# Scan stage: four of sixteen second-half products by GpSimd, with the chain operations placed anew

**Trace summary.** How to read it: one execution, slowest core, us unless ns; L and a number is a source line. 1 busy time by engine, 2 the same in 40 slices (tenths; PEclk the granted TensorE clock), 3 DMA queues, 4 the chain that set the end, 5 groups by cost and what they waited for, 6 DMA issues and landing times. The chain is left out here.

```text
span 5236.7 us, 109508 instructions
## 1 busy us (share of the span) xinstructions
PE 4593.2 (88%) x30645; PEld 2840.0 (54%) x30645; DVE 4222.8 (81%) x10008; ACT 3597.4 (69%) x6866; POOL 1873.5 (36%) x1093
## 2 busy tenths in 40 slices
PE   8899999899999899999999997688888878788886
PEld 8766666566666566666666664233333333333332
DVE  3378878778788677887787884599999999999997
ACT  2267777677777677777677775677767767767664
POOL 3211111011011011110110110677877777777775
PEclk9899999999999899999999998799999999999999
DMA  7243344333444344443334441577778777777776
GB/s 250 63 61 52 51 55 56 53 52 51 55 56 56 48 52 55 56 55 47 53 51 54 56 56 22 171 262 260 263 262 264 260 251 260 267 260 260 258 261 216
DMA packets 387203, 692.21 MB, mean 132 GB/s; under 512 B 49755, under 2 KB 253188, under 8 KB 384260
## 3 DMA queue, kind: packets, MB, share of 16 engines
q1 hardware_dynamic: 386948, 689.39, 52.9%
HBM read 523.03 MB, written 11.26 MB: 102 GB/s over the span
## 5 line engine op out<-in xcount | busy, mean ns | idle before, releaser
L1272 POOL TENSOR_TENSOR arena<-arena 128x916 f32<-128x916 f32 x512 | 1085.0, 2141 | 167.0 <-DVE ps L1601 117.1
L1601 DVE TENSOR_TENSOR_SCAN ps<-ps,arena 128x458 f32<-128x458 f32 x1024 | 1080.9, 1100 | 51.0 <-POOL arena L1272 30.4
L940 DVE TENSOR_REDUCE arena<-ps 128x2 f32<-128x394 f32 (+1 forms) x2048 | 1056.8, 556 | 59.5 <-PE ps L729 52.3
L625 POOL TENSOR_SCALAR arena<-arena 128x788 bf16<-128x788 f32 x128 | 108.8, 850 | 2602.4 <-DVE arena L915 2602.4
L835 ACT ACTIVATE arena<-ps 128x394 f32<-128x394 f32 (+1 forms) x2048 | 901.0, 492 | 118.8 <-PE ps L750 105.9
L1523 ACT ACTIVATE ps<-arena 128x456 f32<-128x456 f32 x1024 | 644.3, 642 | 445.6 <-DVE ps L1601 445.1
L748 PE MATMUL ps<-arena 96*128 96x197 bf16 (+1 forms) x4096 | 805.5, 252 | 51.5 <-DVE arena L955 35.1
L750 PE MATMUL ps<-arena 128*128 128x197 bf16 (+1 forms) x4096 | 801.0, 250 | 0.0
L1399 PE MATMUL ps<-arena,ident 128*128 128x458 f32 x1024 | 529.8, 600 | 218.8 <-DVE arena L1610 216.6
L1610 DVE TENSOR_TENSOR arena<-ps,arena 128x458 f32<-128x458 f32 x1024 | 590.1, 617 | 0.0
L729 PE MATMUL ps<-arena 96*128 96x197 bf16 (+1 forms) x4096 | 538.0, 252 | 7.6 <-DMA arena<-arena 5.7
(11 more groups left out here) (230 smaller groups left out, 7949.6 us busy)
## 6 DMA issues: line engine op xcount, KB each, us to landing
arena<-rows_bc SPq DMA_DIRECT2D x1024, 458.0 KB, 4.9
arena<-arena SPq DMA_DIRECT2D x1536, 98.5 KB, 4.2
arena<-in_x SPq DMA_DIRECT2D x21, 1764.0 KB
out<-arena SPq DMA_DIRECT2D x32, 128.0 KB
rows_bc<-arena SPq DMA_DIRECT2D x64, 57.2 KB
out<-arena SPq DMA_DIRECT2D x32, 101.0 KB
arena<-in_txt SPq DMA_DIRECT2D x32, 32.0 KB, 4.8
arena<-in_L_tok_qkv_w SPq DMA_DIRECT2D x4, 192.0 KB
```

What stands on the lines that cost most here:

```text
L940: dve.tensor_reduce(negmax[0:KT[t], ap, t, 2 * j:2 * j + 2], ps[0:KT[t], j, 0:2 * NT].rearrange("p (b n) -> p b n", b=2), AX.X, ALU.max, n ...
L1272: pool.tensor_tensor(flat(inp[:, n % DEEP]), flat(du[:, par]), bcrep[:, n % RING, 0], ALU.mult).then_inc(sems["m_inp"], 1)
L1601: dve.tensor_tensor_scan(ps[:, 2 + k, 0:S2], ps[:, k, 0:S2], inp[:, n % DEEP, k], 0.0, ALU.mult, ALU.add).then_inc(sems["m_scan"], 1)
```

**Starting point.**

| | before |
|---|---|
| median of 3 runs | 5240.63 us (5232.13 to 5243.64) |
| profiled execution: its time, its span | 5238.44 us, 5236.7 us |
| VectorE (DVE) busy | 4222.8 us, 81% of the span |
| TensorE (PE) busy | 4593.2 us, 88% |
| ScalarE (ACT) busy | 3597.4 us, 69% |
| GpSimd (POOL) busy | 1873.5 us, 36% |
| scans, L1601, x1024 | 1080.9 us busy, 1100 ns each |
| products, L1610, x1024 | 590.1 us busy |
| GpSimd's input products, L1272, x512 | 1085.0 us busy, 2141 ns each |

**Task.**

```
h = concatenate([tok(x), txt], axis=1)
h = h + attn(layernorm(h))       # the layer below
h = h + ffn(layernorm(h))

def _ssm(u, W_x, W_dt, b_dt, A_log, D):          # run forward and on the flipped sequence
    A = -exp(A_log)
    dt, B, C = split(u @ W_x, [DT_RANK, DT_RANK + D_STATE], axis=-1)     # D_STATE = 16
    delta = softplus(dt @ W_dt + b_dt)
    dA = exp(delta[..., None] * A)
    dBx = delta[..., None] * B[:, :, None, :] * u[..., None]
    hs = scan(h = a * h + bx)                     # over the sequence
    return einsum('sbdn,bsn->bsd', hs, C) + u * D
```

**Modification.** In steps 4, 7, 13 and 14 of each unit the second half's scan is written to `prod` in SBUF, and GpSimd multiplies it there by the row of C, right behind its input product of the same step; VectorE does the first half's product alone. TensorE adds that second half up one step later. Waits and counts follow. GpSimd gets two new chain places, `su_hold` and `sd_hold`, at which it waits for VectorE's error operation. `BETWEEN` is filled anew.

```diff
@@ -1042,9 +1042,27 @@
             W[n_] = 2 if n_[:2] == "xz" else 1
         for n_ in ("dt_mm", "dt_out", "sp_exp", "sp_one", "sp_ln", "sp_err", "sp_cor"):
             W[n_] = 2
-        for n_ in "m_inp m_decay m_scan m_prod m_sum".split():
+        SHARED = (4, 7, 13, 14)
+        for n_ in "m_inp m_decay m_scan m_prod m_shared m_sum".split():
             sem(n_)
-            W[n_] = 2 * NS if n_ in ("m_decay", "m_scan", "m_prod") else NS
+            W[n_] = 2 * NS if n_ in ("m_decay", "m_scan") else NS
+        W["m_prod"], W["m_shared"] = 2 * NS - len(SHARED), len(SHARED)
+
+        def nth_prod(n, k):
+
+            if n < 0:
+                return nth_prod(n + NS, k) - W["m_prod"]
+            return 2 * n + k - sum(1 for s_ in SHARED if s_ < n or (s_ == n and k == 1))
+
+        def nth_shared(n):
+
+            if n < 0:
+                return nth_shared(n + NS) - W["m_shared"]
+            return sum(1 for s_ in SHARED if s_ <= n) - 1
+
+        def slot_free(n):
+
+            return n - DEEP + (1 if (n - DEEP) % NS in SHARED else 0)
         s_bout = [sem("s_bout0"), sem("s_bout1")]
         s_brep = [sem(f"s_brep{i}") for i in range(RING)]
         s_crep = [sem(f"s_crep{i}") for i in range(RING)]
@@ -1054,26 +1072,26 @@

         NORMS = ("load", "n_sq", "n_var", "n_rs", "n_norm", "txt", "n_txt", "n_bias", "k_center", "k_sq", "k_var",
                  "k_rs", "k_norm", "k_res", "k_rs2", "k_yn")
-        CONV = ("xz0", "cv0", "xz1", "cv1", "su_exp", "su_ln", "su_err", "su_cor")
+        CONV = ("xz0", "cv0", "xz1", "cv1", "su_exp", "su_ln", "su_err", "su_hold", "su_cor")
         INNER = ("su3", "dt", "cvd", "dbc", "dbc_cp", "spill", "xz2", "z_tanh", "z_half", "z_gate", "sd_exp",
-                 "sd_ln", "sd_err", "sd_cor", "sd3", "du")
+                 "sd_ln", "sd_err", "sd_hold", "sd_cor", "sd3", "du")
         POST = ("gate", "f_center", "f_sq", "f_var", "f_rs", "f_norm", "f_1", "f_gelu", "f_2", "f_add", "f_T", "f_cp", "store0", "store1")
-        BETWEEN = (("k_yn", "gate", "su3", "n_sq"),
-                   ("k_res", "f_center"),
-                   ("load", "f_sq", "f_var", "f_rs"),
-                   ("dt", "cvd", "f_norm"),
-                   ("dbc", "dbc_cp", "n_var", "n_rs"),
-                   ("spill", "xz2", "f_1", "sd_exp"),
-                   ("n_norm", "f_gelu", "z_tanh", "tables", "sd_err"),
-                   ("txt", "z_half", "sd_ln", "sd_cor", "f_2"),
-                   ("n_txt", "n_bias", "f_add", "z_gate", "sd3"),
-                   ("f_T", "xz0", "du"),
-                   ("xz1", "f_cp", "cv0"),
-                   ("k_center", "store0", "cv1"),
-                   ("k_sq",),
-                   ("k_var", "su_exp", "store1"),
-                   ("su_ln", "k_rs", "su_err"),
-                   ("su_cor", "k_rs2", "k_norm"))
+        BETWEEN = (("k_yn", "gate", "n_sq", "f_center", "su3"),
+                   ("f_sq", "f_var"),
+                   ("load", "f_rs"),
+                   ("dt", "cvd"),
+                   ("k_res", "dbc", "dbc_cp", "n_var", "f_norm", "n_rs"),
+                   ("spill", "sd_exp", "f_1"),
+                   ("xz2", "n_norm", "txt", "sd_err", "f_gelu", "sd_hold", "z_tanh", "tables"),
+                   ("sd_ln", "z_half", "f_2", "n_bias", "n_txt", "sd_cor"),
+                   ("sd3", "f_add", "z_gate"),
+                   ("xz0", "xz1", "f_T"),
+                   ("du", "cv0"),
+                   ("cv1",),
+                   ("f_cp",),
+                   ("k_center", "k_sq", "k_var", "store0", "su_exp"),
+                   ("k_rs", "su_ln", "su_err"),
+                   ("k_norm", "store1", "su_hold", "k_rs2", "su_cor"))
         OFFSET = {**{c: 3 for c in NORMS}, **{c: 2 for c in CONV}, **{c: 1 for c in INNER}, **{c: -1 for c in POST}}
         OFFSET["k_res"] = OFFSET["k_yn"] = 2
         assert TAPS == 4 and NS == len(BETWEEN)
@@ -1096,6 +1114,8 @@
                         yield name, 0, n + far
                     elif inner:
                         yield name, 1, n + far - NS
+                    if name == "ahead" and n in SHARED:
+                        yield "shared", 0, n
                 if n > 0 or post:
                     yield ("sum", 0, n - 1) if n > 0 else ("sum", -1, NS - 1)
                 for c in BETWEEN[n]:
@@ -1200,8 +1220,11 @@
                     sp.dma_start(bcrep[:, n % RING, 0], rows_bc[u[1], n, 0:1].broadcast_to((P, 2 * S2))).then_inc(s_brep[n % RING], 16)

                 def spread_c(u, n):
-                    done(sp, "m_prod", u, 2 * (n - RING) + 1)
+                    done(sp, "m_prod", u, nth_prod(n - RING, 1))
                     passed(sp)
+                    if (n - RING) % NS in SHARED:
+                        done(sp, "m_shared", u, nth_shared(n - RING))
+                        passed(sp)
                     sp.dma_start(bcrep[:, n % RING, 1], rows_bc[u[1], n, 1:2].broadcast_to((P, 2 * S2))).then_inc(s_crep[n % RING], 16)

                 def run(u, steps):
@@ -1223,7 +1246,7 @@

             @block.gpsimd
             def _(pool):
-                credit(pool, "k_res sp_cor z_half su_out sd_out du_out m_inp")
+                credit(pool, "k_res sp_cor z_half su_out sd_out du_out m_inp m_shared")
                 for z in (txt_rows, yn.rearrange("p u b n -> p (u b n)"), diagD):
                     pool.memset(z, 0.0).then_inc(s_set, 1)
                 pool.wait_ge(s_set, 3)
@@ -1244,9 +1267,11 @@
                         done(pool, "z_tanh", u)
                         passed(pool)
                         pool.tensor_scalar(lz, lz, 0.5, 0.5, ALU.mult, ALU.add).then_inc(sems["z_half"], 1)
+                    elif name in ("su_hold", "sd_hold"):
+                        done(pool, "sp_err", u, SOFT[name[:2]])
+                        passed(pool)
                     elif name in ("su_cor", "sd_cor"):
                         done(pool, "sp_ln", u, SOFT[name[:2]])
-                        done(pool, "sp_err", u, SOFT[name[:2]])
                         pool.tensor_tensor(lg, lg, ex, ALU.subtract).then_inc(sems["sp_cor"], 1)
                     elif name in ("su3", "sd3"):
                         if name == "su3":
@@ -1271,11 +1296,20 @@
                     done(pool, "m_scan", u, 2 * (n - DEEP) + 1)
                     pool.tensor_tensor(flat(inp[:, n % DEEP]), flat(du[:, par]), bcrep[:, n % RING, 0], ALU.mult).then_inc(sems["m_inp"], 1)

+                def product(u, n):
+
+                    pool.wait_ge(s_crep[n % RING], brep_at(u, n))
+                    done(pool, "m_scan", u, 2 * n + 1)
+                    pool.tensor_tensor(prod[:, n % DEEP, 1], prod[:, n % DEEP, 1], bcrep[:, n % RING, 1, S2:2 * S2],
+                                       ALU.mult).then_inc(sems["m_shared"], 1)
+
                 def run(u, steps):
                     for name, d, n in steps:
                         v = shift(u, d)
                         if name == "ahead":
                             inputs(v, n)
+                        elif name == "shared":
+                            product(v, n)
                         else:
                             chain(name, v)

@@ -1395,11 +1429,15 @@
                         done(pe, "f_gated", shift(u, -1))
                         pe.matmul(ps[:, 4, 0:S2], diagD, uu[:, par, 0, :], start=True, stop=False)
                         pe.matmul(ps[:, 4, 0:S2], diagD, uu[:, par, 1, ::-1], start=False, stop=False)
-                    done(pe, "m_prod", u, 2 * n)
-                    pe.matmul(ps[:, 4, 0:S2], ident[:, :], prod[:, n % DEEP, 0, :], start=False, stop=False)
-                    done(pe, "m_prod", u, 2 * n + 1)
-                    pe.matmul(ps[:, 4, 0:S2], ident[:, :], prod[:, n % DEEP, 1, ::-1], start=False,
-                              stop=(n == NS - 1)).then_inc(sems["m_sum"], 1)
+                    if n - 1 in SHARED:
+                        done(pe, "m_shared", u, nth_shared(n - 1))
+                        pe.matmul(ps[:, 4, 0:S2], ident[:, :], prod[:, (n - 1) % DEEP, 1, ::-1], start=False, stop=False)
+                    done(pe, "m_prod", u, nth_prod(n, 0))
+                    last = pe.matmul(ps[:, 4, 0:S2], ident[:, :], prod[:, n % DEEP, 0, :], start=False, stop=False)
+                    if n not in SHARED:
+                        done(pe, "m_prod", u, nth_prod(n, 1))
+                        last = pe.matmul(ps[:, 4, 0:S2], ident[:, :], prod[:, n % DEEP, 1, ::-1], start=False, stop=(n == NS - 1))
+                    last.then_inc(sems["m_sum"], 1)

                 def run(u, steps):
                     for name, d, n in steps:
@@ -1597,15 +1635,20 @@
                     done(dve, "m_inp", u, n)
                     for k in range(2):
                         done(dve, "m_decay", u, 2 * n + k)
-                        done(dve, "m_prod", u, 2 * (n - 1) + k)
-                        dve.tensor_tensor_scan(ps[:, 2 + k, 0:S2], ps[:, k, 0:S2], inp[:, n % DEEP, k], 0.0,
```

(13 more changed lines are left out.)

**Predicted.** VectorE was taken to set the pace in the scan stage. Per unit, -2.1 (products), -1.4 (wait for ScalarE) and +0.5 us (waits for GpSimd) made -3.0 us, about -93 us over 31 units: 5,148 us, range 5,100 to 5,205.

**After the run.** Change in run time: +0.58%.

| | before | after |
|---|---|---|
| median | 5237.94 us of 4 runs | 5267.58 us of 4 runs (5264.92 to 5272.35) |
| ratio | | 1.0058 (95% interval 1.0044 to 1.0071) |
| profiled execution: its time, its span | 5238.44, 5236.7 us | 5264.92, 5263.1 us |

What follows compares the result with a forecast made beforehand.

Steps and rivals of the forecast that it cites:

- the holds bring little: Scan stage, VectorE's error operation: 1.10 us with GpSimd idle, 1.98 us beside its products; the new holds hardly change that.
- what a product is worth: Scan stage, VectorE: each product removed saves about 0.53 us, four per unit 2.1 us; the scan before it keeps 1.10 us.
- the normalisation product's wait: Scan stage, VectorE: the product's new place ends its wait for ScalarE, 1.4 us per unit.
- VectorE's waits for GpSimd: Scan stage: VectorE already waits about 1.0 us per unit for GpSimd's input products; 0.5 us more was added.
- the 1.07 estimated: GpSimd's time in us for a half-size product, half of its full-width 2.14 us; four per unit make 4.3 us.
- The way to a slower kernel that was named: GpSimd's added 4.3 us fall where VectorE waits for it: +2.2 us per unit, 5,309 us; slower had chance 0.07.

**Why the prediction was wrong.**

The forecast was 5,148 us with 5,100 to 5,205, as -3.0 us per unit; measured were 5267.58 us, +0.96 us per unit, of which 0.67 us lie within the scan stage of the profiled executions.

- **The step that failed: "the holds bring little".** A hold is a new place at which GpSimd waits for VectorE's error operation, the one that computes the rounding error of `1 + e`, twice per unit. The forecast kept the error operation of step 14 at the 1.98 us that the kernel before showed, because an input product of GpSimd stands ahead of the new hold. The place was seen rightly, the price was not. 1.98 us was read as the price of running beside GpSimd, but it was 1.0 us of standing still until GpSimd's product ended and about 1 us of work. In the changed kernel GpSimd has three products in a row at that place, and the operation took about 6.1 us in 26 of 30 units. This is the main cause: VectorE's two error operations of a unit went from 3.06 to 6.58 us, +3.5 us, more than the 2.1 us of products taken off. Moving GpSimd's hold two steps up, to where nothing of GpSimd runs beside the error operation, brought it to 1.11 us and the kernel to 5114.17 us, 153 us less. With the hold moved up by one product it took 4.00 us and the kernel 5222.15 us.
- **The trace of the kernel before held part of the answer.** Its timeline has GpSimd's last product ending at 4033.74 us and the error operation at 4034.72, 0.98 us apart, where a lone one takes 1.10. Reading the end against the other engine's end, and not only the length, would have said that the operation stands still beside GpSimd. It couldn't say for how many products: in the kernel before only one was left when the operation started.
- **Right for VectorE's work, not for the time: what a product is worth.** One product less is 0.53 us less work for VectorE, and the scan before it is 1.08 us into SBUF and 1.10 us into PSUM. But with the new places kept, sharing only steps 4 and 7 took 5224.80 us and sharing none 5227.37: two products per unit, 33 us of VectorE's work, moved the time by 2.6 us, as the scans' wait for ScalarE rose from 51.7 to 79.1 us. What the products bring where GpSimd's hold stands two steps up was not tried.
- **Right: the normalisation product's wait.** 1.4 us per unit of waiting for ScalarE were to go, and went to zero.
- **Wrong in sign, small: VectorE's waits for GpSimd.** 0.5 us per unit were added; in fact the 1.0 us that was there vanished, with no step shared as well. GpSimd was not short of time, although a half-size product took 1.20 us and not the 1.07 estimated: with the hold moved two steps up it was busy 454 to 458 of 500 us and the scans hardly waited for it (2.1 us in the stage).
- **Missed: waits for ScalarE.** The sum had no term for them. The scans' wait for the decays rose by 1.7 us per unit, from 13.0 to 61.4 us between 3300 and 5100 us. With no step shared and the new places kept it was 51.7 us, so most of it came with the new places; which of them costs it was not tried alone. It is about half the size of the main cause, and with GpSimd's hold two steps up and the same table otherwise the scans waited 1.1 us per unit for ScalarE, against 0.4 us in the kernel before.
- **The way to a slower kernel that was named** was GpSimd's added 4.3 us falling into a stretch where VectorE waits for its results. GpSimd's time did hurt, but by blocking a VectorE instruction under way, not by late results.

The Trainium skill, page "SBUF — State Buffer", section "Who interferes with whom", says that a VectorE instruction with two SBUF inputs contends with a GpSimd instruction that reads SBUF, since its second input comes through the shared read interface, and that one with at most one SBUF input, outside the 2-port modes, doesn't. Both agree with this trace: the error operation (two SBUF inputs) was held, while scans and products (one in PSUM) kept 1102 and 615 ns beside the same stream (1100 and 617 ns before). The same page, section "Summary: rules for kernel authors", says that the second of the two to issue blocks until the first finishes. By that rule the operation that started at 4049.84 us would have waited for the one product under way, until 4051.78 us, and ended near 4052.8. In 4 of 30 units the operation did end so, after 2.9 us. This one ended at 4055.95, after two more products, and 25 others ended likewise. So at each seam between products one of the two engines went first, mostly GpSimd. What decides it, no run shows.

**What to carry to other kernels.**

When work moves to an engine that blocks another, ask first which instruction of the other one it blocks, and how long the unbroken stream beside that instruction becomes; an average of busy time doesn't show it. Where an instruction is longer than its shortest copy, compare its end with the end of the other engine's stream: a constant distance means that it stands still beside that engine. Then make a gap on purpose, ahead of the blocked instruction: here a wait of 1.6 us on GpSimd saved 5 us on VectorE. And work taken off the busiest engine is worth only what the next limit leaves of it: here two products per unit bought 2.6 of 33 us.

**What the runs showed of the hardware.**

VectorE's `scalar_tensor_tensor` on 128x916 f32 with both tensors in SBUF took 1.10 us with GpSimd idle. Where it started beside GpSimd's f32 products it took 1.5 to 6.2 us, and in all six kernels it ended 0.97 us after the end of one of them. Mostly that was the last of the unbroken stream: the rows shown have 1.98, 2.94 (twice), 4.00 and 6.11 us. In 4 of 30 units of the changed kernel it was the first of three, and in 6 of 30 with the hold at the end of step 14 the first of two; the product behind it then took 2.0 us instead of 1.19. GpSimd's products that went first seemed to lose nothing: 2.15 us each beside the waiting operation, 2.14 us on average. In one unit the operation started first, 0.4 us ahead of a product: it took 1.10 us, and the product 2.64.
